# Last stage of a soft mixture of experts: logits turned ten banks ahead across groups, and four of sixteen banks of exponentials summed by f32 products

## The diff under test

Turning and exponentials now cross the groups: after product i of run g TensorE turns bank i + 10, counted on into the next group, and ScalarE takes the exponential of bank b + 4 after the high part of bank b; only run 1 still turns ten banks first. VectorE adds twelve banks, two banks ahead: eleven additions instead of fifteen; `total` follows product 5, and after products 6 to 9 four more f32 products (`direct`) add banks 12 to 15 to the same sum in PSUM. In group 0 the four follow the total directly. The result y is taken in two halves, at steps 3 and 4 of the next run instead of both at step 1, and the store waits for the second.

```diff
     AHEAD = 10
     EARLY = 6
 
-    TURNS = [("exp", 0), ("high", 0), ("exp", 1), ("exp", 2), ("high", 1), ("exp", 3), ("high", 2), ("exp", 4), ("high", 3),
-             ("exp", 5), ("exp", 6), ("high", 4), ("exp", 7), ("high", 5), ("exp", 8), ("exp", 9), ("high", 6), ("high", 7)]
-    for b in range(AHEAD, EB):
-        TURNS += [("exp", b), ("high", b - 2)]
-    TURNS += [("high", EB - 2), ("high", EB - 1)]
+    BEHIND, ADDS, TOTAL, DIRECT = 6, 2, EB // 2, 4
+    ADDED = EB - DIRECT
...
-        sum_ready = sem("sum_ready")
+        sum_ready, csum_read = sem("sum_ready"), sem("csum_read")
...
+        quarter_done = sem("quarter_done")
...
+        def lt_bank(n):
+
+            return ps[:, (LT + n % LT_RING) * BANK:(LT + n % LT_RING + 1) * BANK]
+
+        def later(g, b):
+
+            return (g + b // EB, b % EB) if g + b // EB < G else None
...
             def total(g):
 
-                pe.wait_ge(added, (EB - 1) * (g + 1))
+                pe.wait_ge(added, (ADDED - 1) * (g + 1))
                 wait(pe, r_ready, g)
-                pe.matmul(ps[:, SUM * BANK:(SUM + 1) * BANK], m.same[:, :], csum[:, :],
-                          start=True, stop=True).then_inc(sum_ready, 1)
+                pe.matmul(ps[:, SUM * BANK:(SUM + 1) * BANK], m.same[:, :], csum[:, :], start=True, stop=False).then_inc(csum_read, 1)
+
+            def direct(g, b):
+
+                pe.wait_ge(ct_exp, EB * g + b + 1)
+                mm = pe.matmul(ps[:, SUM * BANK:(SUM + 1) * BANK], m.same[:, :], ct[g % 2][:, b, :], start=False, stop=(b == EB - 1))
+                if b == EB - 1:
+                    mm.then_inc(sum_ready, 1)
...
@@ -1390,6 +1402,8 @@
                 elif b + EARLY - 3 < EB:
                     logits_t(0, b + EARLY - 3)
             total(0)
+            for b in range(ADDED, EB):
+                direct(0, b)
...
                 def product(i):
@@ -1398,46 +1412,56 @@
                         pe.wait_ge(c_ready, EB * (g - 1) + 4 * quarter + 4)
                         if g == 1:
                             pe.wait_ge(y_low, quarter + 1)
-                        if quarter == 0:
-                            pe.wait_ge(x_added, g)
+                        if quarter == 0 and g == 1:
+                            pe.wait_ge(gathered, 1)
+                    if quarter == 0 and zt % 2 == 0 and g > 1:
+                        pe.wait_ge(x_added, 2 * (g - 2) + zt // 2 + 1)
                     for kb in range(4 * quarter, 4 * quarter + 4):
                         for k, (cp, y) in enumerate(((0, 0), (0, 1), (1, 0))):
                             mm = pe.matmul(ps[:, (Y + zt) * BANK:(Y + zt) * BANK + D],
                                            ctp[1 - parity][:, kb, cp * BANK + zt * P:cp * BANK + (zt + 1) * P], yp[:, y, kb, :],
                                            start=(kb == 0 and k == 0), stop=(kb == EB - 1 and k == 2))
-                    if i == EB - 1:
+                    if zt == 3:
+                        mm.then_inc(quarter_done, 1)
+                    elif i == EB - 3:
                         mm.then_inc(y_ready, 1)
...
-                if logits:
+                if g == 1:
                     for b in range(AHEAD):
                         logits_t(g, b)
-                        if g == 1 and b == 0:
+                        if b == 0:
                             pe.wait_ge(y_chain, 2)
...
                 for i in range(EB):
                     product(i)
-                    if logits and i + AHEAD < EB:
-                        logits_t(g, i + AHEAD)
-                    if logits and i == EB - 4:
+                    if later(g, i + AHEAD):
+                        logits_t(*later(g, i + AHEAD))
+                    if logits and i == TOTAL - 3:
                         total(g)
+                    if logits and TOTAL - 2 <= i < TOTAL - 2 + DIRECT:
+                        direct(g, ADDED + i - TOTAL + 2)
             groups(run)
...
-            def exp(g, parity, b):
+            def exp(g, b):
                 act.wait_ge(lt_ready, EB * g + b + 1)
-                act.activation(ct[parity][:, b, :], ps[:, (LT + b % LT_RING) * BANK:(LT + b % LT_RING + 1) * BANK], ACT.Exp,
+                if g == 1 and b == 0:
+                    act.wait_ge(e_ready, EB)
+                if g >= 2 and b % 4 == 0:
+                    act.wait_ge(quarter_done, 4 * (g - 2) + b // 4 + 1)
+                act.activation(ct[g % 2][:, b, :], lt_bank(EB * g + b), ACT.Exp,
                                scale=m.unscale[:, 0:1]).then_inc(ct_exp, 1)
...
@@ -1455,22 +1479,16 @@
                 if first:
                     for b in range(NT):
                         make_high(b)
-                    act.wait_ge(e_ready, EB)
-                if logits:
-                    wait(act, y_ready, g)
-                for what, b in TURNS:
-                    if what == "exp" and logits:
-                        exp(g, parity, b)
-                    if what == "high" and first and (b == NT or b and b % 4 == 0):
+                    for b in range(AHEAD - BEHIND):
+                        exp(1, b)
+                for b in range(EB):
+                    if first and (b == NT or b and b % 4 == 0):
                         high_of_y(0 if b == NT else b // 4)
-                    if what == "high" and not (first and b < NT):
+                    if not (first and b < NT):
                         make_high(b)
+                    if later(g, b + AHEAD - BEHIND):
+                        exp(*later(g, b + AHEAD - BEHIND))
             groups(run)
...
             def add(g, b):
 
-                n = (EB - 1) * g + b - 1
+                n = (ADDED - 1) * g + b - 1
                 dve.wait_ge(ct_exp, EB * g + b + 1)
                 wait(dve, added, n)
                 if b == 1:
-                    wait(dve, sum_ready, g)
+                    wait(dve, csum_read, g)
                 dve.tensor_tensor(csum[:, :], ct[g % 2][:, 0, :] if b == 1 else csum[:, :], ct[g % 2][:, b, :], ALU.add).then_inc(added, 1)
...
                 take_expert(b)
                 if b < 3:
                     take_turned(b + 1)
-                if b >= 1:
+                if 1 <= b < ADDED:
                     add(0, b)
...
-            def take_y(g):
-
-                dve.wait_ge(y_ready, g + 1)
-                for half in range(2):
-                    xt = m.x[:, 4 * (g - 1) + 2 * half:4 * (g - 1) + 2 * half + 2, :]
-                    banks = ps[:, (Y + 2 * half) * BANK:(Y + 2 * half + 2) * BANK].rearrange("p (a n) -> p a n", a=2)
-                    last = dve.scalar_tensor_tensor(xt, banks[:, :, 0:D],
-                                                    back[:, 0:1], xt, ALU.mult, ALU.add)
-                last.then_inc(x_added, 1)
+            def take_y(g, half):
+
+                if half == 0:
+                    dve.wait_ge(y_ready, g)
+                else:
+                    dve.wait_ge(quarter_done, 4 * g)
+                xt = m.x[:, 4 * (g - 1) + 2 * half:4 * (g - 1) + 2 * half + 2, :]
+                banks = ps[:, (Y + 2 * half) * BANK:(Y + 2 * half + 2) * BANK].rearrange("p (a n) -> p a n", a=2)
+                dve.scalar_tensor_tensor(xt, banks[:, :, 0:D], back[:, 0:1], xt, ALU.mult, ALU.add).then_inc(x_added, 1)
...
-                    if b == 1 and g > 1:
-                        take_y(g - 1)
+                    if b in (3, 4) and g > 1:
+                        take_y(g - 1, b - 3)
...
                     if logits:
-                        for n in range(max(1, 5 * b // 4), min(EB, 5 * (b + 1) // 4)):
+                        for n in range(max(1, b + ADDS) if b else 1, min(ADDED, b + ADDS + 1)):
                             add(g, n)
                 low(EB - 1)
                 if logits:
                     reciprocals(g, parity)
             groups(run)
-            take_y(G)
+            for half in range(2):
...
             def store(g):
                 o = out.rearrange("a (t p) d -> p (a t) d", p=P)
-                sp.wait_ge(x_added, g + 1)
+                sp.wait_ge(x_added, 2 * g)
                 sp.dma_start(o[:, 4 * (g - 1):4 * g, :], m.x[:, 4 * (g - 1):4 * g, :]).then_inc(stored, 16)
```

More of the change, by code:

```diff
@@ L1339, in logits_t @@
                 wait(pe, ct_exp, n - LT_RING + 1)
-                bank = (LT + b % LT_RING) * BANK
+                bank = lt_bank(n)
                 for zt in range(KB):
-                    pe.matmul(ps[:, bank + zt * P:bank + (zt + 1) * P], lg[:, load % L_RING, zt, at:at + P], m.ident[:, :],
+                    pe.matmul(bank[:, zt * P:(zt + 1) * P], lg[:, load % L_RING, zt, at:at + P], m.ident[:, :],
                               start=(zt == 0), stop=False, is_transpose=True)
-                pe.matmul(ps[:, bank:bank + BANK], m.sameneg[0:3 * PS, :], mct[0:3 * PS, g * BANK:(g + 1) * BANK],
+                pe.matmul(bank, m.sameneg[0:3 * PS, :], mct[0:3 * PS, g * BANK:(g + 1) * BANK],
                           start=False, stop=True).then_inc(lt_ready, 1)
```

(16 more changed lines are left out.)

## What the kernel has to compute

```python
logits = (einsum('tzd,ed->tze', x, phi_w) + phi_b).reshape(t, z, n, p)
D = softmax(logits, axis=3)
C = softmax(logits, axis=2)            # over the 64 experts
X_tilde = tanh(normalise(clip(einsum('tznp,tzd->npd', D, x))))
Y_tilde = einsum('npd,ndH->npH', X_tilde, expert_w) + expert_b[:, None, :]
x = x + einsum('tznp,npH->tzH', C, Y_tilde)
```

## The kernel as it stood

| | before |
|---|---|
| median of 3 runs | 4696.59 us |
| lowest and highest | 4689.64, 4698.04 us |
| the profiled execution: its time, its span | 4697.59 us, 4695.8 us |
| its mean granted TensorE clock | 0.964 of full speed |
| TensorE, VectorE, ScalarE busy, share of the span | 90%, 86%, 69% |
| reciprocals in layer f, first and last start | 2050.6, 2327.7 us |
| reciprocals in layer g, first and last start | 4380.5, 4656.8 us |

### Profiler output for the unedited kernel

How to read it: one execution, slowest core, us unless ns; L and a number is a source line. 1 busy time by engine, 2 the same in 40 slices (tenths; PEclk the granted TensorE clock), 3 DMA queues, 4 the chain that set the end, 5 groups by cost and what they waited for, 6 DMA issues and landing times. The chain is left out here.

```text
span 4695.8 us, 94974 instructions
## 1 busy us (share of the span) xinstructions
PE 4247.9 (90%) x39150; PEld 1886.4 (40%) x39150; DVE 4026.4 (86%) x5551; ACT 3222.9 (69%) x6007; POOL 863.4 (18%) x966
## 2 busy tenths in 40 slices
PE   7799999999999799778897999999999998997798
PEld 4222222322222565547752222222222235655576
DVE  5899999999986898778848999999999858986787
ACT  3377898888998455535434789887899984554444
POOL 2100001100001576600001000011000014764000
PEclk9799999999999899989997999999999999998999
DMA  7100000000000122363140000000000001224531
GB/s 178 63 18 5 2 15 16 9 15 9 2 2 4 56 97 88 122 227 115 37 129 25 19 2 2 16 15 11 14 8 2 2 22 52 97 88 167 178 122 55
DMA packets 96665, 246.75 MB, mean 53 GB/s; under 512 B 14820, under 2 KB 59188, under 8 KB 87860
## 3 DMA queue, kind: packets, MB, share of 16 engines
q1 hardware_dynamic: 91464, 234.10, 13.6%
q0 software_dynamic: 4768, 6.59, 1.2%
HBM read 140.81 MB, written 98.58 MB: 51 GB/s over the span
## 5 line engine op out<-in xcount | busy, mean ns | idle before, releaser
L851 ACT ACTIVATE b_att_pt<-ps 128x512 f32<-128x512 f32 (+3 forms) x2304 | 1145.0, 561 | 209.5 <-PE ps L783 181.2
L851 ACT ACTIVATE a_att_pt<-ps 128x512 f32<-128x512 f32 (+3 forms) x2304 | 1145.2, 561 | 206.1 <-PE ps L783 177.4
L906 DVE TENSOR_REDUCE b_att_mx<-ps 128x2 f32<-128x1024 f32 (+3 forms) x1040 | 1145.8, 1163 | 84.8 <-PE ps L747 72.7
L906 DVE TENSOR_REDUCE a_att_mx<-ps 128x2 f32<-128x1024 f32 (+3 forms) x1040 | 1145.5, 1163 | 82.1 <-PE ps L747 69.7
L802 PE MATMUL ps<-b_att_pt,b_v 128*17 128x256 f32 (+1 forms) x8704 | 671.5, 381 | 10.6 <-ACT b_att_osb L838 9.7
L802 PE MATMUL ps<-a_att_pt,a_v 128*17 128x256 f32 (+1 forms) x8704 | 670.7, 380 | 10.6 <-ACT a_att_osb L838 9.7
L783 PE MATMUL ps<-b_q,b_k 51*128 51x512 f16 (+3 forms) x1152 | 362.3, 369 | 0.4 <-ACT b_att_pt L851 0.4
L783 PE MATMUL ps<-a_q,a_k 51*128 51x512 f16 (+3 forms) x1152 | 361.7, 368 | 0.2 <-ACT a_att_pt L851 0.2
L747 PE MATMUL ps<-a_k,a_q 48*128 48x512 f16 (+3 forms) x1152 | 295.0, 380 | 49.1 <-DVE a_att_mx L906 40.2
L747 PE MATMUL ps<-b_k,b_q 48*128 48x512 f16 (+3 forms) x1152 | 295.3, 379 | 46.9 <-DVE b_att_mx L906 38.6
L783 PE MATMUL ps<-b_att_q,b_att_k 51*128 51x512 f16 (+3 forms) x1152 | 331.9, 365 | 1.3 <-ACT b_att_pt L851 0.8
(11 more groups left out here) (330 smaller groups left out, 6753.1 us busy)
## 6 DMA issues: line engine op xcount, KB each, us to landing
logits_kept<-f_disp_kept SPq DMA_DIRECT2D x64, 512.0 KB, 2.6
f_mix_lg<-logits_kept SPq DMA_DIRECT2D x16, 2048.0 KB, 7.8
logits_kept<-g_disp_kept SPq DMA_DIRECT2D x64, 512.0 KB, 2.6
g_mix_lg<-logits_kept SPq DMA_DIRECT2D x16, 2048.0 KB, 10.5
f_mix_ct<-in_expert_w SPq DMA_DIRECT2D x64, 256.0 KB, 6.5
g_mix_ct<-in_expert_w SPq DMA_DIRECT2D x64, 256.0 KB
a_parts_q<-a_qkv_cut SPq DMA_DIRECT2D x24, 256.0 KB
a_parts_k<-a_qkv_cut SPq DMA_DIRECT2D x24, 256.0 KB
```

The lines of the kernel that those rows point to most:

```text
L851: act.activation(pt[:, s % PT_RING, i, 0:width], ps[:, at:at + width], ACT.Exp, scale=unscale).then_inc(pt_ready, 1)
L906: dve.tensor_reduce(mx[u % 2][:, h:h + 2, t, c], both, AX.X, ALU.max).then_inc(ring_read, 1)
```

## Expected

It took runs as bound by TensorE and VectorE taking turns at the sum, a loop remaining; per layer -3.5 - 3.6 - 2 - 1.5 + 3 = -7.6, twice that -15 us, giving 4681 us, range 4666 to 4696.

## Measured

The edit saved 0.69% of the run time.

The changed kernel takes 4665.69 us, median of five executions (4659.42 to 4672.04), against 4696.59 for the kernel before (4689.64 to 4703.91, five). The ratio is 0.9931, 95% interval [0.9915, 0.9947]: faster by 0.7%. The prediction was 4681 us, range 4666 to 4696; the time lies 0.3 us under that range, and the gain is about twice the one forecast. Products and banks are numbered from 0 throughout.

What follows compares the result with a forecast made beforehand.

Steps and rivals of the forecast that it cites:

- neither engine was full: Combine runs of both mixture layers: 38.33 us with TensorE busy 33.8 and VectorE 33.6, so they take turns.
- The loop of 37.2 us a run: Product 0 to last sum product 24.0 us, then 0.2, reciprocal 3.4, about 9.6 to four cut banks; 1.1 less than now.
- The last run with sums: Last combine run with sums, fewer logits: about 34.5 plus 0.5 for the clock against 38.6, so 3.6 us less.
- the deduction for the clock: Low-clock stretches cost time in the new loop: gain counted as 0.7 for each of five runs; last run 0.5 longer.
- The five runs: Five combine runs per layer, each counted 0.7 us shorter: -3.5 us a layer.
- stretches at a granted clock of 0.91 or 0.96: In the old combine runs they cost nothing because TensorE waits anyway; in the new loop they do cost.
- The cost in group 0: Group 0 has no products to hide the four extra sums: about 3 us later per layer.
- The risk that all four sums run at the low clock: Group 0, part of the strongest way to the other side: nearly 6 us; with its other parts, ending near 4702 us.
- The first run: First combine run of each layer: gives about 2 us.
- The tail: The tail in each layer: gives 1.5 us.
- The later stores: Adverse case: stores waiting for a later taking of y hold back second-layer logit loads; with its other parts, near 4702 us.

## Review

### Why the prediction was wrong

The measured outcome, 31 us faster, comes mainly from the place of the sum. Each run of the combine is a loop: the reciprocal, then 9.5 us in which VectorE and ScalarE make the first four banks of parts, then TensorE's products up to the last product that completes the next sum. In the old order the sum stands behind product 12 (of 0 to 15), the first that needs the last four banks of parts; TensorE waits for VectorE ahead of products 8 and 12, and product 12 starts 35.95 us after the reciprocal in a run of 38.33. Turning the logits across the groups lets the sum be complete after product 9, which needs only the first twelve banks.

By itself, with all fifteen additions on VectorE and without the four f32 sums, this turning ahead took a run from 38.33 to 33.57 us and the program to 4629.9. Of these 4.8 us, 3.4 lie between product 0 and the next reciprocal, with 2.0 of waiting for VectorE among them, and 1.3 lie ahead of product 0; what in the new order saves the 1.3 (y is also taken in two halves there) was not tried apart. The four f32 sums lie in the loop and give back 4 x 0.86 = 3.4 us of each run, which leaves 37.01 and 4665.7. The sums alone, in the old order, made the kernel slower (4723.5), although the four additions less freed 2.0 us of each run there. With the sums only moved two products later, at equal work, a run became 40.94.

Point by point:

- That neither engine was full and that the sum is the place where they take turns: right. The Trainium skill, page "Perfetto Trace Analysis", section "Optimization Strategies", advises to optimise the engines that block the critical path when TensorE idles. The runs agree in part: four additions less took TensorE's waits for VectorE ahead of products 8 and 12 away, but the four sums that bought it made the runs 39.79 to 42.12 us long, and in the shortest runs, with the turning ahead alone, VectorE is busy 33.24 of 33.57 us. A slip without weight: behind the old sum TensorE has three products left (4.09 us), not four.
- The loop of 37.2 us a run, from 24.0 of TensorE, 0.2, the reciprocal and about 9.6 of parts: right, 37.01. The last run with sums, estimated at 34.5 ahead of the clock, took 34.39.
- The step that failed is the deduction for the clock: "in the new loop they do, so I count 0.7 for each of five runs" instead of 1.1, and half a microsecond more in the last run, 2.5 us a layer. The granted clock was 1.00 in all these runs in both layers of the trace, so the term measured nothing, and the whole 1.32 us against 38.33 arrived. The five runs gave 6.7 and 7.0 us instead of 3.5: 2.0 of the difference are this deduction, 1.0 is the loop at 37.01 instead of 37.2, and the rest are old runs above 38.33.
- The prediction has stretches at a granted clock of 0.91 or 0.96 cost nothing in the old order, because TensorE waits anyway: nearly right. Runs at 0.96 took 38.33 us, as TensorE then waited less for VectorE (about 0.4 instead of 1.29 us ahead of product 8); those at 0.91 took 38.46 and 38.71. The row from which it read 38.36 begins 0.35 us behind the reciprocal, which is at 4502.85. That such a stretch costs in the new loop was right in kind: with the turning ahead alone, one run at 0.95 took 35.21 instead of 33.57 us. It did not come in these runs of the changed kernel.
- Why it did not come stays open. In the kernel before, the stretches begin at or just behind the second of two waits for ScalarE (1.35 and 1.02 us) among the ten banks turned ahead at the start of a run, and the change takes those waits away. With the sums alone, where the waits stay, the fall in the clock was there and cost up to 2.3 us a run. But the run at 0.95 fell in the new order too, after a wait of 2.41 us for VectorE ahead of product 0, so that the missing waits keep the clock up is not shown.
- The cost in group 0, where no products hide the four extra sums, forecast at about 3 us, was also too high: 0.7 and 1.4 measured. The risk that all four sums run at the low clock did not come: they took 0.86 us each, in both layers. With four additions less the first sum starts straight behind the last expert and not after a wait of 1.48 us; with all fifteen additions back in the new order, that wait was there again in both layers. In layer g the first sum still ran mostly at the low level (0.59), and the four behind it at the full clock.
- The first run (2 forecast) gave 1.8 in layer f, but only 0.2 in layer g. The granted clock over it rose from 0.82 to 0.89 in layer f and fell from 0.88 to 0.85 in layer g; no run takes this apart. The tail (1.5 forecast) gave 2.4 and 1.8.
- The later stores did not hold back the loads of logits: the runs of layer g, with stores, are as long as those of layer f, without.
- About 5.9 of the 31.9 us between the two spans are outside the last stages, where nothing was forecast. 3.3 of them are within the spread between executions; 2.6 remain without a cause. Without these 5.9 us the time would have been about 4671.6, an estimate from the measured 4665.7, and thus within the range.

The two last stages together gave 26 us where 15 were forecast. The mechanism and the size of the loop were right; the deductions for the clock (5 us in both layers) and for group 0 (3.9 too much) were not, and the first run of layer g took 1.8 of that back.

### What to carry to other kernels

Where two engines take turns and neither is full, look for the loop that goes from one pass to the next, add up its pieces, and ask of each part of a change whether it lies in that loop. Here one part took 4.8 us out of each run and the other put 3.4 back, although it relieved a busy engine. The relief showed only where TensorE had waited for that engine (2.0 us a run in the old order). And before a stretch at a low clock is priced in the new schedule, look at which wait takes its cost up in the old one, and at what the engine did just ahead of it.

### What was not expected of the hardware

The granted clock of TensorE did not follow its idle time. In the kernel with the sum two products later TensorE is busy 36.3 of 40.94 us and waits 2.14 us for ScalarE and soon after 2.54 for VectorE; the clock was 1.00 in all its whole runs. In the old order two waits of 1.35 and 1.02 us less than two microseconds apart came just ahead of the fall to the lower level (0.92 over a run with the sums alone), in some runs and not in others with the same waits (1.00). With the turning ahead alone one run out of ten fell, after a wait of 2.41 us. What decides between these runs was not tried.
